# Splitting the normed rows into high and low parts once, before they are stored, and loading the parts as windows

**Profile.** How to read it: one execution, slowest core, us unless ns; L and a number is a source line. 1 busy time by engine, 2 the same in 40 slices (tenths; PEclk the granted TensorE clock), 3 DMA queues, 4 the chain that set the end, 5 groups by cost and what they waited for, 6 DMA issues and landing times.

```text
span 501.0 us, 12596 instructions; the slowest of 8 cores (494.4 to 501.0 us)
## 1 busy us (share of the span) xinstructions
PE 432.9 (86%) x5500; PEld 381.1 (76%) x5500; DVE 281.7 (56%) x622; ACT 241.1 (48%) x491; POOL 74.3 (15%) x42
## 2 busy tenths in 40 slices
PE   0388789989999989897998988999789998799996
PEld 0377678778979849886998778987689887666586
DVE  3697777777768243756337542275431555757570
ACT  2387888887343043146531445314454225577620
POOL 7000000001500023801230003300003000033200
PEclk9999999999988899999999989999899999999978
DMA  8227900206241279226000060000000000400140
GB/s 204 91 60 203 203 21 1 63 3 154 69 124 40 58 248 212 40 29 148 3 0 3 4 148 1 1 1 4 3 2 1 1 4 3 163 1 14 33 116 19
DMA packets 19561, 31.30 MB, mean 62 GB/s; under 512 B 4133, under 2 KB 17867, under 8 KB 18291
## 3 DMA queue, kind: packets, MB, share of 16 engines
q1 hardware_dynamic: 18474, 28.02, 23.1%
q0 software_dynamic: 352, 2.35, 1.5%
q10 hardware_dynamic: 681, 0.14, 0.2%
HBM read 24.65 MB, written 5.84 MB: 61 GB/s over the span
## 4 chain that ended last, share of the span: by engine, by line
PE 49%; ACT 7%; DVE 6%; issue 1%; ACTq 0%
PE spec_pa L1573 9%; PE spec_pa L1482 7%; PE spec_pa L1508 4%; PE spec_pb L1497 4%; PE spec_pc L1508 4%; PE spec_pm L1520 4%; ACT spec_cols L1701 4%; PE spec_pa L1583 3%; DVE spec_xm L1801 2%; PE spec_pa L1472 2%; PE spec_pm L813 2%; PE spec_pb L1546 2%; PE spec_pm L1606 1%; PE spec_pm L1597 1%; PE spec_pb L1597 1%
## 5 line engine op out<-in xcount | busy, mean ns | idle before, releaser
L1763 DVE COPY spec_chan<-spec_pc 128x512 f32<-128x512 f32 x32 | 22.1, 692 | 94.2 <-PE spec_pc L1508 94.2
L1679 ACT ACTIVATE spec_chan<-spec_pa 128x512 f32<-128x512 f32 x32 | 19.1, 598 | 83.5 <-PE spec_pa L1508 83.5
L674 PE MATMUL front_banks<-front_cml_moved,front_cml_near 128*128 128x128 f32 x240 | 40.8, 294 | 11.1 <-ACT front_cml_moved L519 11.1
L1573 PE MATMUL spec_pa<-spec_cols,spec_chan 128*128 128x96 f32 x384 | 43.5, 275 | 4.4 <-ACT spec_cols L1701 4.4
L1573 PEld LDWEIGHTS spec_pa<-spec_cols,spec_chan 128*128 128x128 f32 x384 | 43.1, 192 | 4.9 <-issue 4.9
L674 PEld LDWEIGHTS front_banks<-front_cml_moved,front_cml_near 128*128 128x128 f32 x240 | 32.4, 196 | 16.4 <-ACT front_cml_moved L519 16.4
L1669 ACT ACTIVATE spec_a<-spec_pa 128x320 f32<-128x320 f32 x64 | 28.0, 437 | 31.7 <-PE spec_pa L1573 23.4
L671 PE MATMUL front_banks<-front_cml_logis,front_cml_near 128*128 128x128 f32 x240 | 38.0, 282 | 5.9 <-DVE front_cml_logis L570 5.9
L671 PEld LDWEIGHTS front_banks<-front_cml_logis,front_cml_near 128*128 128x128 f32 x240 | 34.2, 198 | 7.9 <-issue 6.0
L1482 PE MATMUL spec_pa<-kept_fw,spec_a 128*128 128x96 f32 x320 | 37.4, 278 | 0.0
L1482 PEld LDWEIGHTS spec_pa<-kept_fw,spec_a 128*128 128x128 f32 x320 | 36.7, 191 | 0.6 <-ACT spec_a L1669 0.2
(11 more groups left out here) (264 smaller groups left out, 884.3 us busy)
## 6 DMA issues: line engine op xcount, KB each, us to landing
spec_wt<-table_mix_w SPq DMA_DIRECT2D x4, 1800.0 KB, 11.1
front_cml_win<-scratch_xnp SPq DMA_DIRECT2D x9, 245.6 KB
front_sph_w<-table_sph_w POOLq DMA_DIRECT2D x2, 1024.0 KB, 13.0
scratch_sphere<-front_gate_last_mats SPq DMA_DIRECT2D x1, 1976.0 KB, 7.1
spec_raw_mats<-scratch_sphere SPq DMA_DIRECT2D x1, 1976.0 KB, 7.5
front_cml_x<-x SPq DMA_DIRECT2D x2, 512.0 KB, 7.4
front_cml_near<-table_near SPq DMA_DIRECT2D x1, 1024.0 KB, 13.0
front_normed<-scratch_xnp SPq DMA_DIRECT2D x1, 618.8 KB, 5.3
```

The source lines that it names most:

```text
L674: mm = nc.tensor.matmul(cols(acc, c), mats(1, c), cols(moved, c), start=False, stop=c == PER - 1, skip_group_check=True)
L1573: mm = nc.tensor.matmul(pa[:, t % 2, m * WIDE:(m + 1) * WIDE], chan[:, h, :], cols[:, h * CS:h * CS + WIDE], start=m == 0, stop=True, skip ...
L1763: nc.vector.tensor_copy(chan[:, 4 * t:4 * t + 4, :].rearrange("p h f -> p (h f)"), pc[:, 0, :]).then_inc(c_out_v, 1)
```

**Starting point.**

| what | value |
|---|---|
| time, median of 3 runs | 503.61 us (500.58, 503.61, 511.43) |
| the profiled execution: its own time, and the span of its slowest core | 502.82 us, 501.0 us |
| busy in the span: TensorE, VectorE, ScalarE, GpSimd | 86%, 56%, 48%, 15% |
| 24 to 32 us (step 0): busy TensorE, VectorE, ScalarE, GpSimd | 7.53, 7.59, 7.60, 0.00 us |
| 94 to 100 us (a plain step): busy TensorE, VectorE, ScalarE | 5.56, 4.45, 4.96 us |
| granted TensorE clock, 24 to 124 us | 1.00 |
| window transfers `win<-xnp` | 9 of 245.6 KB and 3 of 163.8 KB |
| mean of one split of a window pair: ScalarE L483, VectorE L589 (x11 each) | 642 ns, 698 ns |
| splits of `normed` on ScalarE L1005: step 12 (x2), step 13 (x3) | 0.72 us, 1.05 us |
| sigmoids L496 of the last pairs start at | 100.45, 106.43, 113.03, 119.40 us |
| store of the normed rows `xnp<-xn` issued, time to landing | 29.61 us, 4.2 us |
| GpSimd TENSOR_TENSOR, 120x256 float32 (L995) | 690 ns |
| relu of pair 0 (L489) starts at | 51.03 us |

**Computes.**

```python
def _L0_conv_ref(x, K_local, Wp, bp, Wu, bu, Wg1, bg1, Wg2, bg2):
    drive = x[:, :C_OUT]
    grid = drive
    for _ in range(15):                                   # coupled map
        mapped = R * grid * (1.0 - grid)
        local = _conv(mapped, K_local, groups=C_OUT)
        physics = (1.0 - EPS) * mapped + EPS * local
        grid = (1.0 - BETA) * physics + BETA * drive
    cml_out = jnp.clip(grid, 0.0001, 1.0 - 0.0001)
    h = jax.nn.relu(_conv(x, Wp, bp))                     # automaton, 3x3
    nca_out = jax.nn.sigmoid(_conv(h, Wu, bu))            # 1x1
    gin = jnp.concatenate([x, cml_out, nca_out], axis=1)
    g = jax.nn.sigmoid(_conv(jax.nn.relu(_conv(gin, Wg1, bg1)), Wg2, bg2))   # gate
    return g * cml_out + (1.0 - g) * nca_out

x = x + _L0_conv_ref(_gn(x), ...)
x = x + _L1_conv_ref(_gn(x), ...)    # sphere convolution
x = x + _L2_conv_ref(_gn(x), ...)    # spectral stage
x = x + _L3_conv_ref(_gn(x), ...)    # sphere convolution
```

**Change tried.** The high part of the normed rows is made once, in `xh`, by ScalarE, during steps 0 and 1, and the low part by GpSimd, in place in `xn`. Both are stored, to two scratch tensors, and the windows of the automaton and of the gate are loaded as high and low parts, 24 transfers in place of 12 and 2 in place of 1. The splits at tile 3 of steps 2 to 13 go away. The row of ones of the windows is written by GpSimd where it was loaded.

```diff
-    win, win_hi = ph.sb("win", [K, WIN1, ROWP]), ph.sb("win_hi", [K, WIN1, ROWP], F32R)
-    win_lo = ph.sb("win_lo", [K, 2, 2, ROWP], F32R)
+    win_hi, win_lo = (ph.sb(n, [K, WIN1, ROWP], F32R) for n in ("win_hi", "win_lo"))
...
+    xh = ph.sb("xh", [H, C, ROWP], F32R)
...
-        for dst in (xnp, cmp_, ncp):
+        for dst in (xnh, xnl, cmp_, ncp):
...
-        sp.wait_ge(rows_laid, 2 * TILES)
-        sp.dma_start(xnp[1:H + 1], xn[:, :, :]).then_inc(xn_stored, 16)
-        sp.wait_ge(xn_stored, 16)
-        sp.wait_ge(bordered, 96)
+        sp.wait_ge(hi_laid, TILES)
+        sp.dma_start(xnh[1:H + 1], xh[:, :, :].bitcast(F32)).then_inc(xn_stored, 16)
+        sp.wait_ge(lo_laid, TILES)
+        sp.dma_start(xnl[1:H + 1], xn[:, :, :]).then_inc(xn_stored, 16)
+        sp.wait_ge(xn_stored, 32)
+        sp.wait_ge(bordered, 128)
+        sp.wait_ge(win_blank, 2)
         for i, (a, b) in enumerate(PARTS):
-            for kx in range(3):
-                p = kx * (R1 + 2) * C
-                sp.dma_start(win[p:p + (R1 + 2) * C, 2 * a:2 * b, 0:ROWP - 2],
-                             windows_of(xnp, 2 * a * R1, (R1 + 2) * C, R1, 2 * (b - a), kx, ROWP - 2)).then_inc(loaded[i], 16)
+            for win, rows in ((win_hi, xnh), (win_lo, xnl)):
+                for kx in range(3):
+                    p = kx * (R1 + 2) * C
+                    sp.dma_start(win[p:p + (R1 + 2) * C, 2 * a:2 * b, 0:ROWP - 2].bitcast(F32),
+                                 windows_of(rows, 2 * a * R1, (R1 + 2) * C, R1, 2 * (b - a), kx, ROWP - 2)).then_inc(loaded[i], 16)
...
+        pool.wait_ge(zeroed, 1)
+        nc.gpsimd.memset(win_hi[96:K, :, :].bitcast(F32), 1.0).then_inc(win_blank, 1)
+        nc.gpsimd.memset(win_lo[96:K, :, :].bitcast(F32), 0.0).then_inc(win_blank, 1)
+        for t in range(TILES):
+            pool.wait_ge(hi_laid, t + 1)
+            x = xn[:, PER * t:PER * (t + 1), :]
+            nc.gpsimd.tensor_tensor(x.bitcast(F32R), x, xh[:, PER * t:PER * (t + 1), :].bitcast(F32), ALU.subtract).then_inc(lo_laid, 1)
         nc.gpsimd.memset(nout[:, :, :], 0.0).then_inc(nzeroed, 1)
...
-        def split_windows(n):
-            act.wait_ge(loaded[part_of(n)], 16 * 3)
-            if n == 0:
-                act.wait_ge(one_in, 16)
-            nc.scalar.activation(win_hi[:, 2 * n:2 * n + 2, 0:ROWP - 2], win[:, 2 * n:2 * n + 2, 0:ROWP - 2], ACT.Copy).then_inc(split_hi, 1)
+        def high_rows(t):
+            act.wait_ge(rows_laid, 2 * (t + 1))
+            nc.scalar.activation(xh[:, PER * t:PER * (t + 1), :], xn[:, PER * t:PER * (t + 1), :], ACT.Copy).then_inc(hi_laid, 1)
...
+                    if t:
+                        high_rows(t - 1)
+                if (i, t) == (1, 0):
+                    high_rows(TILES - 1)
...
-                if t == 3 and split_at(i) is not None:
-                    split_windows(split_at(i))
...
-                    if split_at(i) is not None:
-                        low_windows(split_at(i))
...
         def conv_of(n):
-            pe.wait_ge(split_lo, n + 1)
+            pe.wait_ge(loaded[part_of(n)], 16 * 6)
...
# gate_and_sphere
-        sp.dma_start(normed[:, :, :].bitcast(F32), windows_of(xnp, 0, K, R2, WIN2, 0, ROWP)).then_inc(loaded[NORMED], 16)
+        for dst, rows in ((normed_hi, xnh), (normed, xnl)):
+            sp.dma_start(dst[:, :, :].bitcast(F32), windows_of(rows, 0, K, R2, WIN2, 0, ROWP)).then_inc(loaded[NORMED], 16)
...
-        if i in ROWS_AT:
-            act.wait_ge(loaded[NORMED], 16)
-            for v in ROWS_AT[i]:
-                high_part(act, v, NORMED)
...
-        for v in ROWS_AT.get(i, ()):
-            low_part(dve, v, NORMED)
...
+        pe.wait_ge(loaded[NORMED], 32)
```

More of the change, by code:

```diff
@@ L197, in laid_out @@
             w[:, h + y, :, h, :] = inp["L0_conv_Wp"][:, :, y, :].transpose(2, 1, 0)
-    c["nca_w"], c["nca_one"] = m, np.ones((1, WIN1, ROWP - 2), np.float32)
+    c["nca_w"] = m
     m = z(R1, HID, R1, C)
@@ L368, in sb, with norm_map_and_nca @@
         return self.memory.enter_context(self.nc.sbuf_tensor(f"{self.ph.name}_{self.name}_{name}", shape, dtype))
-def norm_map_and_nca(nc, ph, k, src, xnp, cmp_, ncp, banks, matrices, work, wbias, rates, dc):
+def norm_map_and_nca(nc, ph, k, src, xnh, xnl, cmp_, ncp, banks, matrices, work, wbias, rates, dc):
     J = W // 2
@@ L385, in norm_map_and_nca @@
     spread, dev = ph.sb("spread", [H, C, B, 3]), ph.sb("dev", [H, 2, C, B])
-    loaded_x, mask_in, blank, bordered, normed, rows_laid, xn_stored = (ph.sem(n) for n in ("loaded_x", "mask_in", "blank", "bordered", "normed", "rows_laid", "xn_stored"))
+    loaded_x, mask_in, blank, bordered, normed, rows_laid, hi_laid, lo_laid, xn_stored = (
+        ph.sem(n) for n in ("loaded_x", "mask_in", "blank", "bordered", "normed", "rows_laid", "hi_laid", "lo_laid", "xn_stored"))
     measured, mean_done, spread_done, var_done, norm_step, rooted, norm_ready, centred = (
@@ L411, in norm_map_and_nca @@
     mean, var = point[:, 0, 0:C * B], point[:, 1, 0:C * B]
-    one_in, ntables, weights, nzeroed, nstored = (ph.sem(n) for n in ("one_in", "ntables", "weights", "nzeroed", "nstored"))
+    win_blank, ntables, weights, nzeroed, nstored = (ph.sem(n) for n in ("win_blank", "ntables", "weights", "nzeroed", "nstored"))
     loaded = [ph.sem(f"loaded{i}") for i in range(len(PARTS))]
-    split_hi, split_lo, conv_done, hi_ready, lo_ready, point_done, nout_ready = (
-        ph.sem(n) for n in ("split_hi", "split_lo", "conv_done", "hi_ready", "lo_ready", "point_done", "nout_ready"))
+    conv_done, hi_ready, lo_ready, point_done, nout_ready = (
+        ph.sem(n) for n in ("conv_done", "hi_ready", "lo_ready", "point_done", "nout_ready"))
     def part_of(n):
@@ L422, in pair_at @@
         return i - 3 if 0 <= i - 3 < PAIRS else None
-    def split_at(i):
-        return i - 2 if 0 <= i - 2 < PAIRS else None
     def by_pair(ap):
@@ L502, in on_scalar @@
             act.dma_start(dst[:, :], k[t]).then_inc(ntables, 16)
-        act.dma_start(win[K - 1:K, :, 0:ROWP - 2], k["nca_one"]).then_inc(one_in, 16)
         act.wait_ge(rate_step, 3)
@@ L581, in automaton_matrices @@
             nc.vector.tensor_tensor(wumat_lo[:, :], wumat[:, :], wumat_hi[:, :].bitcast(F32), ALU.subtract).then_inc(weights, 1)
[L583 to L589, removed]
         def low_hidden(n):
@@ L621, in on_vector @@
             if t == 0:
-                dve.wait_ge(xn_stored, 16)
+                dve.wait_ge(xn_stored, 32)
             dve.wait_ge(grid_ready, i * TILES + t + 1)
@@ L683, in conv_of @@
             for v in range(2):
-                high, low = win_hi[:, 2 * n + v, :], win_lo[:, n % 2, v, :]
+                high, low = win_hi[:, 2 * n + v, :], win_lo[:, 2 * n + v, :]
                 for part, (w, x) in enumerate(((wmat_hi, high), (wmat_hi, low), (wmat_lo, high))):
@@ L709, in norm_map_and_nca @@
     stage.conv_done, stage.laid, stage.norm_ready = conv_done, laid, norm_ready
-    stage.split_lo, stage.lo_ready, stage.nout_ready, stage.sums_read, stage.nstored, stage.stored = split_lo, lo_ready, nout_ready, sums_read, nstored, stored
+    stage.lo_ready, stage.nout_ready, stage.sums_read, stage.nstored, stage.stored = lo_ready, nout_ready, sums_read, nstored, stored
     return stage
@@ L869, in columns, with gate_and_sphere @@
         return mats.rearrange("p (a o) -> p a o", o=C)[:, :, o]
-def gate_and_sphere(nc, ph, k, x0, xnp, cmp_, ncp, x1, x2, banks, normed, normed_hi, wmat, wmat_hi, wmat_lo, first, matrices, mats, ahead, sphere, sphere_stored, moments):
+def gate_and_sphere(nc, ph, k, x0, xnh, xnl, cmp_, ncp, x1, x2, banks, normed, normed_hi, wmat, wmat_hi, wmat_lo, first, matrices, mats, ahead, sphere, sphere_stored, moments):
     K = M = (R2 + 2) * C
@@ L882, in gate_and_sphere @@
     rest_hi, rest_lo = (ph.sb(n, [K, WIN2, 2, ROWP], F32R) for n in ("rest_hi", "rest_lo"))
-    whole_rows = lambda v, src: normed[:, v, :].bitcast(F32) if src == NORMED else rest[:, v, src - 1, :]
+    whole_rows = lambda v, src: rest[:, v, src - 1, :]
     high = lambda v, src: normed_hi[:, v, :] if src == NORMED else rest_hi[:, v, src - 1, :]
@@ L919, in on_sync @@
         first.store_part(sp, 1)
-        sp.dma_start(normed[:, :, :].bitcast(F32), windows_of(xnp, 0, K, R2, WIN2, 0, ROWP)).then_inc(loaded[NORMED], 16)
-        sp.wait_ge(first.split_lo, first.pairs)
+        for dst, rows in ((normed_hi, xnh), (normed, xnl)):
+            sp.dma_start(dst[:, :, :].bitcast(F32), windows_of(rows, 0, K, R2, WIN2, 0, ROWP)).then_inc(loaded[NORMED], 16)
+        sp.wait_ge(first.conv_done, first.pairs)
         for dst, src in ((b1c, "gate_b1"), (w2mat, "gate_u"), (b2c, "gate_b2"), (mask, "gatemask")):
@@ L1046, in beside_tensor @@
             pe.wait_ge(conv1.mats_lo, C)
-    WEIGHTS_AT, ROWS_AT = 4, {STEPS - 3: range(2), STEPS - 2: range(2, WIN2)}
+    WEIGHTS_AT = 4
     def on_scalar(act):
@@ L1131, in conv_of @@
```

(9 more changed lines are left out.)

**After the run.** Slower: a run takes 3.6% more time than it did.

The kernel after takes 526.76 us (median of 4 runs, 519.89 to 537.56) where the kernel before takes 504.55 us on the same chip. The ratio of the runs is 1.0356, with a 95% interval of 1.0294 to 1.0417: slower by 3.6%, about 18 us. The rows of this profile are used here for the first stage only.

The account below looks back on a forecast made before the run. The prediction took TensorE to set the pace in the 15 steps. It added 2 us of ScalarE work and an 11 us stall, less 4.5 us gained: 8.5 us more, so 511 us, range 503 to 517.

Parts of the forecast that it names:

- the time at which the weights land: SyncE's queue: the gate's weights, issued near 61 us in place of 45.24, land near 74 us, before at 57.9.
- this stall: ScalarE reaches the gate's weights near 63 us and stands for about 11 us, with the whole loop behind it.
- The prediction's other way to the same figure: Transfers at about 205 GB/s: windows 5.4 MB, second sphere table 1.0, weights 0.5 take 32 us from 41, landing near 74.
- more work for ScalarE in step 0: Step 0, ScalarE busy 7.60 of 8 us: four more activations of about 0.65 us each, counted as 2 us.
- The shorter steps: Steps 5 to 13 without the window split gain 3.5 us, two steps without gate splits 1.0: 4.5 us in all.
- The windows of the first pair: Pair 0's windows land near 50 us, about when they are wanted; no cost was added for them.
- The strongest way to the other side: Transfers run at 288 GB/s, the weights land by 64 us, the stall vanishes, and the kernel takes 501 us.

Follow-up runs that it names:

- both edits: The changed kernel with the gate's weights issued ahead of the windows and GpSimd's blanking started after VectorE's casts: 507.50 us, ratio 0.995 to the kernel before.

**Why the prediction was wrong.**

The main cause of the loss is the place of one transfer in a queue. The gate's weights (506 KB) stand behind the window transfers in SyncE's queue; the change made 24 of the 12, so that the weights landed at 80.2 us where ScalarE wanted them at 66.9. ScalarE stood for 13.3 us in its program order, and the loop with it. With that transfer alone issued ahead of the windows the time fell from 1.036 to 1.009 of the kernel before, and the gate started 13.7 us earlier (138.0 to 124.3 us). With the weights alone made late in the kernel before, the time rose to 1.029. The Trainium skill, page "DMA: Bandwidth & Descriptors", section "Two DMAs through the same engine are not ordered", states that within one queue of one DMA engine the descriptors start in order. No run shows the order of the starts itself, but the landings fit it: behind the windows the weights landed 14.0 us after their issue, and behind eleven tables of some 1 MB in all 6.3 us.

**The step that failed is the time at which the weights land.** The prediction had this stall as its largest cost, and had its size wrong. It doubled the 11.32 us in which the 12 window transfers had been issued, so that the weights were issued near 61 us, and had them landed near 74. The 24 transfers took 28.0 us to issue, the first six 2.9 us and the other eighteen 25.1; the weights were issued at 66.2 and landed 14.0 us later, at 80.2. That the issue is held back by the transfers themselves once some are under way is an inference from these times and was not tested. The prediction's other way to the same figure also fell short. From 41 to 78 us the core's transfers ran at the 205 GB/s that it had taken, but they moved some 7.6 MB and not the 6.9 MB it had added up; and 6.9 MB at that rate are 34 us, not its 32.

How this makes the loss is best counted from the moment at which ScalarE takes the weights to the gate's first product, in medians of the 8 cores:

- **The weights are taken 19.9 us later** (80.7 us in place of 60.8). The prediction had some 13: 2 us of more work for ScalarE in step 0, and 11 us of standing.
- **The shorter steps give 5.6 us back.** From the weights to the gate the kernel before takes 60.9 us, and the changed kernel with the weights first, where nothing stalls, 55.3. The prediction had 4.5 us and the mechanism right: it took 0.4 us for each plain step, from a shifted copy that starts earlier, and a step fell by 0.5 us, from 5.97 to 5.47.
- **The pause costs 2.2 us beyond its length, which the prediction put at nothing.** From the weights to the gate the kernel after takes 57.5 us and not 55.3. On the slowest core the granted clock is still 0.50 for some 3 us after TensorE's products begin again. With the late weights put into the kernel before, the same stretch takes 2.0 us more than without.

The sum is 19.9 - 5.6 + 2.2 = 16.5 us; the gate starts 16.3 us later.

Three further points did not decide the size of the loss:

- **What was left out: the move of GpSimd's blanking.** The prediction went through GpSimd's new work only for when the stores could start. It did not ask what the old work behind it would now run beside. The blanking, which sets the automaton's output tile to zero, moved from 5 us to 32.5 us, onto the two casts with which VectorE makes the automaton's matrices. They took 4.7 us instead of 0.2, and TensorE ran dry. From the first copy of normed rows into their tile ("laid") to the relu of the automaton's first pair (relu 0) the kernel after took 36.1 us, and 29.8 with the blanking started after the casts. But this is no term of the measured loss. With the blanking moved behind the casts, and nothing else changed, the kernel took 1.034 of the kernel before and the gate started at 137.9 us, since ScalarE then stood 19.0 us for the weights and not 13.3. Only with the weights early does it count: taking the blanking away from the casts was worth 7.1 us there, at the start of the gate.
- **More work for ScalarE in step 0, said to be 2 us: the number came out, its cause is not isolated.** With the blanking out of the way, laid to relu 0 takes 29.8 us against 27.8 before. ScalarE's timeline has no wait through step 0 there, and its four new copies start 0.55 us before what follows them, 2.2 us in all. But over the same time four instructions of VectorE take 1.1 to 1.4 us beside GpSimd's subtractions in place of 0.42, 3.2 us more in all, which the prediction did not have, and no run separates the two.
- **The windows of the first pair, said to land about when they are wanted: right.** With the weights issued ahead of the windows and the blanking started after the casts, laid to relu 0 is again 29.8 us, and no product of the first pair waits for a window.

The strongest way to the other side, in which transfers at 288 GB/s bring the weights by 64 us, did not come: they stayed near 205 GB/s.

The Trainium skill, page "SBUF — State Buffer", section "Who interferes with whom", states that VectorE shares a pair of memory ports with GpSimd as an exclusive lock; that a copy or cast can run in a mode that needs both and is then fully blocked for the whole of a GpSimd instruction that was issued first; and that a VectorE instruction with two inputs in SBUF contends with a GpSimd instruction that reads, not with one that only writes. The traces agree: the casts were held to the end of a 4.9 us blanking that only writes; the instruction of VectorE that applies the coupled map, and reads the grid twice from SBUF, took 0.43 us beside that blanking and 1.19 us beside the subtraction, which reads. Which mode the casts ran in, no trace shows. By that rule the hold at step 0 could have been looked for ahead of the run, in the program order of GpSimd and of VectorE.

What stays open: the time of the kernel after rose by about 18 us, its gate starts 16.3 us later, and where the rest goes was not settled. With both edits the gate starts 4.5 us earlier than in the kernel before, and the time is lower by 2.5 us (0.5%), with an interval that holds zero. The two traces are of different chips and cores and show other granted clocks in the later stages (0.83 before and 0.87 with both edits from 140 to 180 us, but 0.98 and 0.93 from 180 to 500 us), so what became of the other 2 us was not settled either.

**What to carry to other kernels.**

When a change adds transfers to a queue, list what stands behind them in that queue, with the time at which each is wanted: here no product waited for one of the windows, 2.7 MB more than before, once the table was ahead of them, and that one table behind them cost over 13 us. When it adds work to an engine off the critical path, look also at the old work that it pushes later and at what will run beside it; the trace before can show what such work does to its neighbours, as the 2.66 us of a small VectorE instruction beside the blanking did here. A pause of TensorE cost some 2 us more than its length here, twice, with the granted clock lower for some time after it; and a delay ahead of a late transfer is hidden by the wait for it, so an experiment on such a delay must first take the wait away.

**What the runs showed that was not expected.**

- A VectorE cast of 96 columns took 4.7 us, 24 times its 0.20 us, beside a GpSimd blanking of 24 partitions, and 0.20 us once the blanking started after it.
- Taking 6.3 us of delay out of the first steps changed nothing at the end (gate at 137.9 us in place of 138.0): the wait for the transfer grew from 13.3 to 19.0 us.
- After a pause of 13.95 us TensorE's first four products took 1.22 us instead of 0.71, and the granted clock was 0.69 on the mean of 82 to 88 us.
- In the kernel before, an instruction of VectorE on 128x12 elements took 2.66 us and ended with the blanking, so the hold could be seen before the change.
